# First attention stage: order of TensorE's blocks, place of the fold, and the last step of the row maximum

## The diff under test

The blocks of TensorE come in another order within a head: forward pieces 3 and 4 go behind the next head's first scores, the weighing of slot 1 goes behind them, and the fold stands at the end of every fourth head. The fold writes into the ring of the forward pieces (32 columns wide, not 9), with a number of its own in the ring, and VectorE takes it out, not ScalarE; the buffer of outputs waiting for it has 8 places, not 4. The last step of the maximum runs on GpSimd as four small operations, without the negation; the key row holds -1 where it held 1. GpSimd's other work is cut into parts between these.

```diff
-        w.stack64, w.fold = sb("a0_stack64", [P, 64], F16), sb("a0_fold", [P, VW])
+        w.stack64, w.fold = sb("a0_stack64", [P, 64], F16), sb("a0_fold", [P, 32])
...
+        TURNED = 8
+        BIAS_AT = 4 * CONTEXT_PIECES + 8
...
-        turned = m.xn[:, 0:8, :].rearrange("p (n a) d -> p n (a d)", a=2)
+        turned = m.xn[:, 0:2 * TURNED, :].rearrange("p (n a) d -> p n (a d)", a=2)
...
-        lowest = sb("a0_lowest", [P, 4, TT], F16)
+        largest, part_max = sb("a0_largest", [P, 4, TT], F16), sb("a0_part_max", [P, 2, TT])
...
-        psA, psF, psO = m.psT, m.psO[:, T:2 * T], m.psO[:, 0:T]
+        psA, psO = m.psT, m.psO[:, 0:T]
...
+        def piece_number(n, i):
+            folds = [gr for gr in range(GROUPS0) if (4 * gr + 8, 5) <= (n, i)]
+            return 8 * n + i + len(folds)
+
+        def fold_number(gr):
+            return min(8 * (4 * gr + 8) + 5, 8 * HEADS) + gr
...
                 def gather(gr):
+                    p = fold_number(gr)
                     pe.wait_ge(out_taken, 4 * gr + 4)
+                    pe.wait_ge(a_read, p - 2)
                     for hh in range(4):
-                        ins = nc.tensor.matmul(psF[32 * hh:32 * hh + VW, :], fold[:, :], turned[:, hh, :],
-                                               start=False, stop=False, skip_group_check=True)
-                    ins.then_inc(fold_full, 1)
+                        ins = nc.tensor.matmul(psA[p % 3][32 * hh:32 * hh + 32, 0:T], fold[:, :],
+                                               turned[:, (4 * gr + hh) % TURNED, :], start=True, stop=True,
+                                               skip_group_check=True)
+                    ins.then_inc(a_full, 1)
...
                     if head:
                         cover(it, 0)
                         score(it, 0)
-                    forwards(it + AHEAD0, [3, 4])
+                    forwards(it + AHEAD0, [5, 6])
                     if 0 <= it - 1 < HEADS:
                         weigh(it - 1, 2)
-                    if it >= 5 and it % 4 == 1:
-                        gather(it // 4 - 1)
-                    forwards(it + AHEAD0, [5])
+                    forwards(it + AHEAD0, [7])
                     if head:
                         score(it, 3)
+                    forwards(it + AHEAD0 + 1, [0])
+                    if head:
                         cover(it, 2)
                         score(it, 2)
-                    forwards(it + AHEAD0, [6, 7])
+                    forwards(it + AHEAD0 + 1, [1, 2])
                     if head:
                         weigh(it, 0)
-                        weigh(it, 1)
-                    forwards(it + AHEAD0 + 1, [0])
                     if 0 <= it + 1 < HEADS:
                         score(it + 1, 1)
-                    forwards(it + AHEAD0 + 1, [1, 2])
+                    forwards(it + AHEAD0 + 1, [3, 4])
+                    if head:
+                        weigh(it, 1)
+                    if it >= 4 and it % 4 == 0:
+                        gather(it // 4 - 1)
...
                 def take_out(n):
-                    if n >= 4:
-                        act.wait_ge(fold_full, n // 4)
-                    nc.scalar.copy(turned[:, n % 4, :], psO).then_inc(out_taken, 1)
-
-
-                def take_folded(gr):
-                    act.wait_ge(fold_full, gr + 1)
-                    nc.scalar.copy(w.folded[:, gr, :], psF[:, 0:T])
+                    if n >= TURNED:
+                        act.wait_ge(a_full, fold_number((n - TURNED) // 4) + 1)
+                    nc.scalar.copy(turned[:, n % TURNED, :], psO).then_inc(out_taken, 1)
...
                 def row_max(n, i):
                     t, j = i // 4, i % 4
-                    dve.wait_ge(a_full, 8 * n + i + 1)
...
+                    if i == 0 and n >= 2:
+                        dve.wait_ge(max_done, n - 1)
+                    p = piece_number(n, i)
+                    dve.wait_ge(a_full, p + 1)
...
-                def negative_max(n):
-                    dve.wait_ge(a_read, 8 * n + 8)
-                    if n >= 4:
-                        dve.wait_ge(max_stored[n % 2], 32 * (n // 2 - 1))
-                    nc.vector.tensor_reduce(lowest[:, n % 4, :], top[:, n % 2, :, :], AX.X, ALU.max,
-                                            negate=True).then_inc(max_done, 1)
+                def take_folded(gr):
+                    p = fold_number(gr)
+                    dve.wait_ge(a_full, p + 1)
+                    nc.vector.tensor_copy(w.folded[:, gr, :], psA[p % 3][:, 0:T]).then_inc(a_read, 1)
...
                     if 0 <= it + AHEAD0 < HEADS:
-                        for i in range(3, 8):
+                        for i in range(5, 8):
                             row_max(it + AHEAD0, i)
-                        negative_max(it + AHEAD0)
                     if 0 <= it + AHEAD0 + 1 < HEADS:
-                        for i in range(3):
+                        for i in range(5):
                             row_max(it + AHEAD0 + 1, i)
+                    if it >= 4 and it % 4 == 0:
+                        take_folded(it // 4 - 1)
...
+                def maximum(n):
+                    pool.wait_ge(a_read, piece_number(n, 7) + 1)
+                    if n >= 4:
+                        pool.wait_ge(max_stored[n % 2], 32 * (n // 2 - 1))
+                    for t in range(TT):
+                        ins = nc.gpsimd.tensor_scalar(part_max[:, n % 2, t:t + 1], top[:, n % 2, t, 0:1], top[:, n % 2, t, 1:2],
+                                                      top[:, n % 2, t, 2:3], ALU.max, ALU.max)
+                    ins.then_inc(max_partial, 1)
+                    pool.wait_ge(max_partial, n + 1)
+                    for t in range(TT):
+                        ins = nc.gpsimd.tensor_scalar(largest[:, n % 4, t:t + 1], part_max[:, n % 2, t:t + 1],
+                                                      top[:, n % 2, t, 3:4], None, ALU.max)
+                    ins.then_inc(max_done, 1)
...
+                for it in range(-AHEAD0, HEADS):
+                    if it + AHEAD0 < HEADS:
+                        maximum(it + AHEAD0)
+                    k, part_of = it // 4 - 2, it % 4
+                    if 0 <= k < CONTEXT_PIECES and part_of < 3:
+                        normalise_piece(k, part_of)
+                    if it == BIAS_AT:
+                        step(nc.gpsimd.tensor_scalar(m.bo0[:, :], m.bo0[:, :], m.gates[:, 0:1], None, ALU.mult))
+                    if BIAS_AT < it <= BIAS_AT + 4:
+                        add_bias(it - BIAS_AT - 1)
...
-        out[j, 0:PIECE[j]] = 1
+        out[j, 0:PIECE[j]] = -1
```

More of the change, by code:

```diff
@@ L499, in attend0 @@
     exp_done, pv_done, out_taken = (s.sem(f"a0_{n}") for n in ("exp_done", "pv_done", "out_taken"))
-    fold_full, bias_added = s.sem("a0_fold_full"), s.sem("a0_bias_added")
+    max_partial = s.sem("a0_max_partial")
     cleared, opened = s.sem("a0_cleared"), s.sem("a0_opened")
@@ L543, in give_max @@
                         sp.dma_start(queries[r:r + 1, buf, hh, :].rearrange("o (p t) -> o p t", t=TT),
-                                     lowest[:, n % 4:n % 4 + 1, :]).then_inc(max_stored[n % 2], 16)
+                                     largest[:, n % 4:n % 4 + 1, :]).then_inc(max_stored[n % 2], 16)
                 def load_context(k):
@@ L570, in _ @@
                             sp.wait_ge(b_full, 4 * last + 4)
-                            sp.wait_ge(a_full, 8 * last + 8)
+                            sp.wait_ge(a_full, piece_number(last, 7) + 1)
                             sp.wait_ge(max_stored[last % 2], 32 * (last // 2 + 1))
@@ L591, in forward @@
                         pe.wait_ge(w.group_loaded[buf], GROUP_LOADS * (n // 4 // KEPT0 + 1))
-                    p = 8 * n + i
+                    p = piece_number(n, i)
                     if p >= 3:
@@ L731, in _ @@
                         act.wait_ge(pv_done, it)
-                    if it >= 5 and it % 4 == 1:
-                        take_folded(it // 4 - 1)
                     if 0 <= it - 1 < HEADS:
@@ L747, in row_max @@
                     t, j = i // 4, i % 4
-                    dve.wait_ge(a_full, 8 * n + i + 1)
-                    nc.vector.tensor_tensor_reduce(junk[:, (8 * n + i) % 3, 0:PIECE[j]], psA[(8 * n + i) % 3][:, 0:PIECE[j]],
+                    if i == 0 and n >= 2:
+                        dve.wait_ge(max_done, n - 1)
+                    p = piece_number(n, i)
+                    dve.wait_ge(a_full, p + 1)
+                    nc.vector.tensor_tensor_reduce(junk[:, p % 3, 0:PIECE[j]], psA[p % 3][:, 0:PIECE[j]],
                                                    mask[:, t, PIECE_AT[j]:PIECE_AT[j] + PIECE[j]], 1.0, LOWEST, ALU.add, ALU.max,
                                                    top[:, n % 2, t, j:j + 1]).then_inc(a_read, 1)
-                def negative_max(n):
-                    dve.wait_ge(a_read, 8 * n + 8)
-                    if n >= 4:
```

(36 more changed lines are left out.)

## What the kernel has to compute

```python
# B=8, T=256, S=1601, E=128, H=16, D=8
q = (query @ Wq.T + bq).reshape(B, T, H, D).transpose(0, 2, 1, 3)
k = (key @ Wk.T + bk).reshape(B, S, H, D).transpose(0, 2, 1, 3)
v = (value @ Wv.T + bv).reshape(B, S, H, D).transpose(0, 2, 1, 3)
scores = jnp.einsum('bhtd,bhsd->bhts', q, k) * D ** -0.5
scores = scores + attn_mask[None, None, :, :]
scores = jnp.where(pad, -jnp.inf, scores)
probs = jax.nn.softmax(scores, axis=-1)
out = jnp.einsum('bhts,bhsd->bhtd', probs, v)
return out.transpose(0, 2, 1, 3).reshape(B, T, E) @ Wo.T + bo
```

## Where the time went without the edit

| | us |
|---|---|
| three timed runs | 1126.27, 1132.11, 1134.24 (median 1132.11) |
| the profiled execution, own time | 1120.36 |
| its span, slowest core | 1118.5 |
| spans of the 8 cores | 1106.7 to 1118.5 |
| granted clock of the cores | 0.916 to 0.929 |

### One profiled run, no edit

One profiled execution on the slowest core, in us unless ns is written; L12 is line 12 of the kernel. 1 busy time (PEld: TensorE's weight loads), 2 busy tenths in 40 slices (PEclk: granted clock), 3 DMA queues, 4 the chain that ended last, 5 costly groups with the idle time before them and its releaser, 6 DMA issues. The chain is left out here.

```text
span 1118.5 us, 28686 instructions; the slowest of 8 cores (1106.7 to 1118.5 us)
## 1 busy us (share of the span) xinstructions
PE 986.7 (88%) x10912; PEld 497.3 (44%) x10912; DVE 905.0 (81%) x3121; ACT 778.2 (70%) x1079; POOL 221.6 (20%) x193
## 2 busy tenths in 40 slices
PE   5667999999999999999999999996363688999967
PEld 3543344444444444444444444436243455556646
DVE  6616999999999999999999999957798677775316
ACT  3423899999999999999999999992250154445432
POOL 2112011111000000000000000001344178788820
PEclk9877899999999999999999999998565599999979
DMA  7793111211111111111111111001700302312010
GB/s 202 210 311 119 26 36 38 52 39 40 30 23 27 22 26 23 23 27 23 26 23 23 27 22 27 13 1 48 260 0 1 74 21 55 68 23 50 2 52 6
DMA packets 81254, 59.31 MB, mean 53 GB/s; under 512 B 44580, under 2 KB 72694, under 8 KB 80733
## 3 DMA queue, kind: packets, MB, share of 16 engines
q1 hardware_dynamic: 81117, 57.48, 19.7%
HBM read 40.74 MB, written 9.09 MB: 45 GB/s over the span
## 5 line engine op out<-in xcount | busy, mean ns | idle before, releaser
L704 ACT ACTIVATE a_probs<-psS 128x1024 f32<-128x1024 f32 (+2 forms) x512 | 438.6, 863 | 30.0 <-PE psS L625 14.3
L749 DVE CUSTOM_DVE_ANT_0 a_junk<-psT,a_mask 128x384 f16<-128x384 f32 (+1 forms) x683 | 372.3, 572 | 12.2 <-PE psT L597 7.4
L625 PE MATMUL psS<-a_queries,a_keys 64*128 64x256 f16 x1664 | 215.2, 275 | 0.7 <-ACT psS L712 0.5
L640 PE MATMUL psX<-a_probs,a_values 128*9 128x256 f32 x3072 | 213.8, 381 | 0.0
L597 PE MATMUL psT<-a_keys,a_queries 64*128 64x384 f16 (+1 forms) x683 | 199.3, 340 | 0.7 <-DVE a_top L749 0.6
L749 DVE CUSTOM_DVE_ANT_0 a_junk<-psX,a_mask 128x384 f16<-128x384 f32 (+1 forms) x341 | 194.7, 571 | 5.1 <-PE psX L597 2.8
L610 PE MATMUL psS<-a_mask_t,a_stack 128*64 128x512 f16 (+1 forms) x1024 | 146.5, 366 | 3.9 <-ACT a_probs L704 0.8
L712 ACT COPY psS<-a_filling 128x1024 f32<-128x1024 f32 x128 | 130.1, 1017 | 9.2 <-PE psS L661 5.1
L597 PE MATMUL psX<-a_keys,a_queries 64*128 64x384 f16 (+1 forms) x341 | 115.8, 340 | 0.3 <-DVE a_top L749 0.2
L625 PEld LDWEIGHTS psS<-a_queries,a_keys 64*128 64x128 f16 x1664 | 65.6, 94 | 101.7 <-issue 94.6
L1179 POOL MEMSET r_ones<- 128x128 f16 x1 | 0.2, 204 | 492.4 <-POOLq L818 492.4
(11 more groups left out here) (392 smaller groups left out, 1361.3 us busy)
## 6 DMA issues: line engine op xcount, KB each, us to landing
a_kd<-p_kst SPq DMA_DIRECT2D x16, 416.0 KB, 9.1
p_ctxT<-in_ctx_t SPq DMA_DIRECT2D x6, 832.0 KB, 12.0
a_keys<-a_kd SPq DMA_DIRECT2D x96, 51.0 KB
a_both<-a_made_first SPq DMA_DIRECT2D x32, 132.0 KB, 2.4
a_queries<-a_lowest SPq DMA_DIRECT2D x256, 0.5 KB, 2.1
a_queries<-a_qd SPq DMA_DIRECT2D x64, 52.0 KB
a_both<-a_made_last SPq DMA_DIRECT2D x32, 100.1 KB, 2.3
a_keys<-a_kd SPq DMA_DIRECT2D x96, 24.0 KB
```

The lines of the kernel that those rows point to most:

```text
L625: ins = nc.tensor.matmul(m.psS[:, o:o + T], keys[r, 4 * buf + hh, key_cols(cs[x])], queries[r, buf, hh, :], start=False, stop=True, skip_g ...
L640: ins = nc.tensor.matmul(psO[o:o + VW, :], w.values[:, b, PROB_ORDER[at], h, :], probs[:, n % 2, at, :], start=(sl == 0), stop=False, skip ...
L704: nc.scalar.activation(dst, slot_chunks0(sl), ACT.Exp).then_inc(exp_done, 1)
L749: nc.vector.tensor_tensor_reduce(junk[:, (8 * n + i) % 3, 0:PIECE[j]], psA[(8 * n + i) % 3][:, 0:PIECE[j]], mask[:, t, PIECE_AT[j]:PIECE_A ...
```

## Measured

New time over old: 1.015, so slower.

The changed kernel takes 1146.93 us (median, 1145.55 to 1150.08) where the kernel before takes 1130.51 us beside it. The ratio is 1.015 with a 95% interval of 1.0106 to 1.0195, so it is slower by about 16 us. I had predicted 1109 us, in a range of 1096 to 1131. In some executions the cores of one die show a clearly lower granted clock and the time is some per cent longer; such executions are left out of every median and ratio from here on.

What follows compares the result with a forecast made beforehand. The prediction took VectorE to bound most heads of the first attention stage. A head was to fall from 5.00 to 4.82 us: 0.18 us times 128 heads, 23 us less, giving 1109 us, range 1096 to 1131.

Steps and rivals of the forecast that it cites:

- moving that step to GpSimd frees 0.31 us of every head: First attention stage, VectorE: without the small maximum, the gap between two 384-wide reductions falls from 0.79 to 0.48 us.
- the term of 0.24 us: VectorE's busy time saved per head by moving the small maximum: 0.31 us freed, of which about 0.07 us was idle.
- The floors: Least time per head in the first attention stage: VectorE 4.84 - 0.24 + 0.09 = 4.69 us; ScalarE 4.72 - 0.09 = 4.63 us.
- the 4.82 us a head: Forecast head time in the first attention stage, down from 5.00 us, set above the floors because three engines share three banks.
- TensorE's work stays: First attention stage: TensorE keeps its work, with as many changes between full and half height; no size given.
- less delay from its new place: The fold, every fourth head: it now stands beside other full-height blocks; ScalarE had waited 11.5 us in 25 copies for it.
- GpSimd's step was no bottleneck: GpSimd's four tiny operations per head add only latency: under 3 us, with the result wanted about two heads later.
- My rival: TensorE bounds; VectorE starves between pieces 4 and 5, fold holding one of three banks: 5.10 us a head, about 1145 us.

## Review

### Why the prediction was wrong

The change was meant to relieve the first attention stage: a last small maximum went from VectorE to GpSimd, a fold's copy from ScalarE to VectorE, and TensorE's blocks were put in another order. I forecast 1109 us, 23 us less than the 1132 us then known for the kernel before. It took 1147 us, 1.015 times the kernel before.

**The main cause is the new order of TensorE's blocks.** With GpSimd's step taken back to VectorE, the new kernel still took 1146.1 us, 1.0144 times before, so the loss lies in what is left of the change: the order of the blocks with the fold's place in it (and a deeper buffer of outputs and GpSimd's other work in parts, for which no wait in the traces speaks). In every head ScalarE fills a PSUM bank with the mask, TensorE adds the next head's first scores to it, covers another bank with the mask and makes scores there, and ScalarE takes their exponentials. The weighing of slot 1 (the product of one group of exponentials with the values) used to run while ScalarE filled. The change puts it behind the next head's first scores, which have to wait for that fill, and ahead of the cover and scores that ScalarE needs next. In the new kernel 2.17 us now pass from the fill's end until ScalarE can take these scores, while it has only two exponentials (1.72 us) to do, and it idles 0.52 us in an ordinary head. Since ScalarE's next fill comes behind this wait, the chain closes on itself: an ordinary head takes 5.02 us where it took 4.91, and in all 128 heads that and the fold come to about 17 us. With this one move alone made in the old kernel, the same 0.52 us appeared, an ordinary head took 5.05 us, and the kernel took 1156.5 us, 1.0235 times before.

**It is not the only limit of the new order.** With the two weighings put together again in the new kernel the time was 1141.5 us, 1.0119 times before, and a head was as long as with them apart (5.14 us on average, for 5.13). The wait for the fill vanished, but TensorE then made no forward piece (a block of scores for VectorE's row maximum) for 1.2 us, and VectorE ran dry for 0.40 us a head, with nothing left for it in the ring of three PSUM banks. With the forward pieces also moved ahead of the scores it was 1142.4 us. So the move of the weighing is enough to cause such a loss, as the old kernel showed, but undoing it is not enough to win it back. That the new order holds a second loop of about the same length is argued from the traces of those two kernels; which wait ends last there stays open. The forward pieces' new places and the fold in their banks were not run alone.

**The step that failed first: "moving that step to GpSimd frees 0.31 us of every head".** I had read the 0.79 us between two of VectorE's reductions, 0.48 us being normal, as the price of the small maximum between them. It was the wait for TensorE. In one head of the old kernel the matmul that the second reduction reads ended at 409.91 us, the small maximum ended at 409.91 us too, and the reduction began at 409.95. The step filled a hole. With it alone moved to GpSimd in the old kernel, and GpSimd's result awaited only in front of a reduction that follows another without a gap, the kernel took 1124.0 us, 0.998 times before, and a head 4.91 us as before: the term of 0.24 us measured nothing. With it put back on VectorE in the new kernel it was 1146.1 us, as without. VectorE's share of 96.8% had counted this free step as need. The floors that I built on it (4.69 us a head) were thus no floors of the loop that set the time, and with them fell the 4.82 us a head that I had forecast.

The Trainium skill, Perfetto Trace Analysis, Identifying the Most-Contended Engine, says to optimize the engine with the highest occupancy first, TensorE being judged by other measures. By that rule VectorE's relief should have paid; the run at 0.998 disagrees for this step. The same page, under Optimization Strategy, says that a gap which repeats on the engine that should be saturated can mean too few buffers in SBUF or PSUM. The trace of the new kernel has a gap of 0.38 us a head on VectorE, beside a ring of three banks, but TensorE made that piece right behind the scores and did not wait for a bank, so the gap comes from the order here. No run had a fourth bank.

**The second step: "TensorE's work stays".** Its amount did, its place did not. I counted work and changes of height, and did not ask for each moved block which wait had hidden it and which chain it enters.

**The fold.** I expected less delay from its new place. A head with a fold took 5.24 us for 4.91 without; in the new kernel it takes 5.45 us for 5.02. The fold stands in the closed chain, right ahead of the cover, and costs 0.43 us, where it had cost 0.33: ScalarE's wait grows from 0.52 to 0.95 us in such a head. So I take it that ScalarE no longer having to copy it is worth nothing, since ScalarE waits anyway; that was not run alone.

**What held.** GpSimd's step was no bottleneck in the new kernel, as forecast. My rival, that the new order starves VectorE and a head takes 5.10 us (1145 us), had the right size, and I gave slower by over 1% a chance of only 0.09. Its number came near by luck, though. VectorE's idle time came before piece 3, not between pieces 4 and 5; TensorE, which it took for the bound, waited 29.9 us in 500 us for ScalarE's fill; and ScalarE's wait was left out.

**The clock is not the cause.** In the profiled execution of the new kernel core 4's granted clock was 0.83 between 125 and 200 us, near the stage's start, while core 7 had 1.00, the full clock. The stretch is the same, core 4 and then core 7 (us, busy time of PE, PEld, DVE, ACT, POOL, clock, DMA share, GB/s):

```profile
125.00:200.00 75.00, 73.86 (x854) 23.97 (x842) 66.76 (x233) 61.99 (x82) 21.84 (x63) 0.83 0.14 31
```

```profile
125.00:200.00 75.00, 70.41 (x921) 25.86 (x917) 69.24 (x254) 65.58 (x88) 24.41 (x70) 1.00 0.17 38
```

From the first to the last exponential of the stage, core 7 took 656.4 us and core 5, which had the lower clock, 663.6 us. In the old kernel core 7 took 637.2 us; in both kernels its clock was 1.00 from 125 us on. So the change costs about 19 us on a core whose granted clock is the same in both kernels, and the lower clock some 5 to 7 us on the cores that have it. Those were six of the eight cores in this execution and none in the old kernel's. In the profiled execution of the old kernel with the maximum on GpSimd and the wait moved, two cores had 0.85 in the same stretch, the slowest among them, and that kernel was no slower than before. Whether the change makes the lower clock more frequent was not settled.

### What to carry to other kernels

Before you price a step by the gap it stands in, look up when the input of the next instruction was ready: a step that ends before that cost nothing here, however full its engine looked. Before you move a block on an engine that others wait for, write down the loop it leaves and the loop it enters, and sum the one it enters against what the other engine has to do meanwhile. Spread work evenly only within what each release allows.

### What the runs showed of the hardware

A wait that had long been satisfied cost nothing in front of an instruction that followed others without a gap, and it cost 0.11 us in front of one on which an idle engine was waiting. With the extra wait there, the reduction began 0.51 us after its matmul's issue, without it 0.40 us. Every head was longer by the same 0.11 us, and over 128 heads the kernel took 1.0118 times the old kernel's time with the wait there and 0.9982 times with the wait moved. (The run that moved the wait also made its buffer four deep.) The Trainium skill, Perfetto Trace Analysis, Identifying Dependency Chains, says that an instruction which waits on several engines may get EventSemaphore instructions inserted ahead of it; the 0.11 us fits that, though no row here shows the inserted instruction.

Tiny operations were dear on GpSimd, as far as the profile's rough times there tell: a 128x1 maximum took 0.36 us (with two scalars) or 0.28 us (with one), four of them and the wait between about 1.3 us a head, against 0.16 us for the one reduction on VectorE. Nothing waited for them here.
